# Output stage: z and residual of seven chunks loaded into memory that is dead in the scans' last pass, scale and bias on ScalarE, the product with z on GpSimd

## The diff under test

In the scans' last pass, SyncE loads z and residual of chunks 0 to 6, from the fourth unit of that pass on. They go into `bt` (three slots) and into the half of `u` that the last pass does not read; the other slots, eleven in all, are further parts of that half of `u`. In the output stage y of chunk 0 is issued ahead of the weights. VectorE multiplies both halves with the deviation in one operation (the deviation stays in PSUM, in two alternating banks), ScalarE applies scale and bias, one operation a half, and GpSimd multiplies with z, at the head of its step for chunk k-3.

```diff
+def zx_slots(u, bt):
+    slots = [(bt[0:P, 2 * m], bt[0:P, 2 * m + 1]) for m in range(BT_DEPTH // 2)]
+    for m in range(ZX_DEPTH - BT_DEPTH // 2):
+        at = (L // 2 + m * 4 * NPX) % L
+        slots.append(tuple(u[0:P, at + i * 2 * NPX:at + (i + 1) * 2 * NPX].rearrange("p (h n) -> p h n", h=2) for i in range(2)))
+    return slots
+
+def load_zx(sp, d, zx, zx_loaded, s):
+    px = bass.ds(s * NPX, NPX)
+    for dst, name in zip(zx[s % ZX_DEPTH], ("sz", "x4")):
+        sp.dma_start(dst, d[name].rearrange("b (h p) n -> b p h n", h=2)[0, :, :, px]).then_inc(zx_loaded[s % ZX_DEPTH], DMA)
...
 # scans, SyncE
+                n = x.n - LAST_START - 3
+                if 0 <= n < ZX_EARLY:
+                    if n == 0:
+                        sp.wait_ge(scanned, LAST_START * STATES)
+                        sp.wait_ge(du_ready, LAST_START)
+                        sp.wait_ge(y_begun, ALL[LAST_START].begun)
+                    load_zx(sp, d, zx, zx_loaded, n)
...
 # output stage, SyncE
+            load_y(0)
             for dst, src in loads:
                 sp.dma_start(dst[:], src).then_inc(w_loaded, DMA)
-            for s in range(DEEP):
-                load_y(0, s, s, waits=False)
-                load_zx(0, s, s)
+            for s in range(1, DEEP):
+                load_y(s)
             for s in range(DEEP, 2 * DEEP - 1):
-                load_y(0, s, s - DEEP)
-            image(0, False)
+                load_y(s)
+                load_late(s + ZX_EARLY - DEEP)
+            for s in range(CHUNKS):
+                store(s)
+                if s + 2 * DEEP - 1 < CHUNKS:
+                    load_y(s + 2 * DEEP - 1)
+                if s + ZX_EARLY + DEEP - 1 < CHUNKS:
+                    load_late(s + ZX_EARLY + DEEP - 1)
...
 # GpSimd
+            def times_z(k):
+                pool.wait_ge(affine_done, k.q + 1)
+                pool.wait_ge(zx_loaded[k.q % ZX_DEPTH], (k.q // ZX_DEPTH + 1) * 2 * DMA)
+                nc.gpsimd.tensor_tensor(yz[k.p][:], yz[k.p][:], zx[k.q % ZX_DEPTH][0], ALU.mult).then_inc(yz_ready, 1)
             def step(k):
+                if k.back(3).is_real:
+                    times_z(k.back(3))
                 if k.is_real:
                     sum_y(k)
                 if k.back(1).is_real:
                     sum_squares(k.back(1))
...
 # VectorE
-            def scale(k):
+            def normalize(k):
                 dve.wait_ge(r_ready, k.q + 1)
                 dve.wait_ge(yc_ready, k.q + 1)
-                for h in range(2):
-                    last = nc.vector.scalar_tensor_tensor(yn[k.p][:, h], yn[k.p][:, h], ln_gb[:, h, 0:1],
-                                                          rstd[:, 1, :], ALU.mult, ALU.mult)
-                last.then_inc(yr_done, 1)
+                dve.wait_ge(sq_ready, k.q + 1)
+                r = var_ps[k.i % 2][:].unsqueeze(1).broadcast_to([P, 2, NPX])
+                nc.vector.tensor_tensor(yn[k.p][:], yn[k.p][:], r, ALU.mult).then_inc(yr_done, 1)
-            def times_z(k):
-                dve.wait_ge(yr_done, k.q + 1)
-                dve.wait_ge(zx_loaded[k.p], (k.turn + 1) * 2 * DMA)
-                for h in range(2):
-                    last = nc.vector.scalar_tensor_tensor(yz[k.p][:, h], yn[k.p][:, h], ln_gb[:, h, 1:2],
-                                                          sz[k.p][:, h], ALU.add, ALU.mult)
-                last.then_inc(yz_ready, 1)
             def step(k):
                 if k.back(1).is_real:
                     center(k.back(1))
                 if k.back(2).is_real:
-                    scale(k.back(2))
+                    normalize(k.back(2))
                 if k.back(4).is_real:
                     add_x4(k.back(4))
-                if k.back(2).is_real:
-                    times_z(k.back(2))
...
 # ScalarE
+            def affine(k):
+                act.wait_ge(yr_done, k.q + 1)
+                if k.q >= DEEP:
+                    act.wait_ge(o_ready, k.q - DEEP + 1)
+                for h in range(2):
+                    last = nc.scalar.activation(yz[k.p][:, h], yn[k.p][:, h], ACT.Identity, scale=ln_gb[:, h, 0:1],
+                                                bias=ln_gb[:, h, 1:2])
+                last.then_inc(affine_done, 1)
             def step(k):
                 if k.back(2).is_real:
                     deviation(k.back(2))
                 if k.back(1).is_real:
                     square(k.back(1))
+                if k.back(2).is_real:
+                    affine(k.back(2))
...
 # TensorE, variance; its step stays project(k-3, 0), mean(k), project(k-3, 1), variance(k-1)
-                pe.wait_ge(r_ready, k.q)
-                nc.tensor.matmul(stat_ps[1][:], mean_w[:], sq_sum[:], start=True, stop=True).then_inc(var_ready, 1)
+                if k.q >= 2:
+                    pe.wait_ge(yr_done, k.q - 1)
+                nc.tensor.matmul(var_ps[k.i % 2][:], mean_w[:], sq_sum[:], start=True, stop=True).then_inc(var_ready, 1)
```

More of the change, by code:

```diff
@@ L1881, in scan_units, with selective_scans @@
     return units
-def selective_scans(nc, d):
+OUT_DEPTH = 4
+BT_DEPTH = 6
+ZX_EARLY, ZX_DEPTH = 7, 11
+def zx_slots(u, bt):
[8 more added lines that the diff above has]
+        sp.dma_start(dst, d[name].rearrange("b (h p) n -> b p h n", h=2)[0, :, :, px]).then_inc(zx_loaded[s % ZX_DEPTH], DMA)
+def selective_scans(nc, d, u, bt, zx, zx_loaded):
     with ExitStack() as ctx:
@@ L1904, in selective_scans @@
         DTS_STEPS, BCS_STEPS = 4, 8
-        BT_DEPTH, BT_AHEAD = 6, 4
+        BT_AHEAD = 4
         DTS_ROWS, BT_ROWS = SEGMENTS * 2 * RANK, SEGMENTS * 2 * BY_POOL
@@ L1908, in selective_scans @@
         TURN_AT = [*range(8, 8 + DTS_STEPS), *range(20, 20 + BCS_STEPS)]
-        u = sb("u", [LANES, L])
         y = sb("y", [LANES, L // 2])
@@ L1920, in selective_scans @@
         zero = sb("zero", [LANES, 2])
-        bt = sb("bt", [LANES, BT_DEPTH, BY_POOL, UNIT])
         turn_in = bt[0:DTS_ROWS + BT_ROWS, 0:4].rearrange("p i s x -> p (i s x)")
@@ L1977, in selective_scans @@
         ADDED_BOTH = ALL[TILE_START].added
+        LAST_START = len(ALL) - OUT_UNITS
         U_LOADS = (2, 3)
@@ L2518, in _, with output_projection @@
             walk(body)
-OUT_DEPTH = 4
-def output_projection(nc, d, stored):
+def output_projection(nc, d, stored, zx, zx_loaded):
     with ExitStack() as ctx:
@@ L2546, in output_projection @@
         y = [sb(f"y{p}", [P, 2, NPX]) for p in range(DEEP)]
-        sz = [sb(f"sz{p}", [P, 2, NPX]) for p in range(DEEP)]
-        x4 = [sb(f"x4{p}", [P, 2, NPX]) for p in range(DEEP)]
         yn = [sb(f"yn{p}", [P, 2, NPX]) for p in range(DEEP)]
@@ L2554, in output_projection @@
         sq_sum = sb("sq_sum", [P, NPX])
-        rstd = sb("rstd", [P, 2, NPX])
-        stat_ps = [ps(f"stat_ps{i}", [P, NPX]) for i in range(2)]
+        log_var = sb("log_var", [P, NPX])
+        mean_ps = ps("mean_ps", [P, NPX])
+        var_ps = [ps(f"var_ps{i}", [P, NPX]) for i in range(2)]
         o_ps = [ps(f"o_ps{p}", [P, 2, NPX]) for p in range(2)]
@@ L2561, in output_projection @@
         y_loaded = [sem(f"y_loaded{p}") for p in range(DEEP)]
-        zx_loaded = [sem(f"zx_loaded{p}") for p in range(DEEP)]
         y_summed = sem("y_summed")
@@ L2571, in output_projection @@
         yr_done = sem("yr_done")
+        affine_done = sem("affine_done")
         yz_ready = sem("yz_ready")
@@ L2578, in output_projection @@
         loads = [(ln_gb, d["ln4_gb"]), (w_out, d["w_out"])]
-        zv, x4v, ov = (d[k].rearrange("b (h p) n -> b p h n", h=2) for k in ("sz", "x4", "out"))
+        ov = d["out"].rearrange("b (h p) n -> b p h n", h=2)
         yv = d["ys"].rearrange("(b h p) n -> b p h n", b=1, h=2)
@@ L2607, in _, with load_y, load_late, store @@
         def _(sp):
+            def load_y(s):
+                if s >= DEEP:
+                    sp.wait_ge(yc_ready, s - DEEP + 1)
+                sp.dma_start(y[s % DEEP][:], yv[0, :, :, bass.ds(s * NPX, NPX)]).then_inc(y_loaded[s % DEEP], DMA)
+            def load_late(s):
+                if s >= ZX_DEPTH:
+                    sp.wait_ge(out_ready, s - ZX_DEPTH + 1)
+                load_zx(sp, d, zx, zx_loaded, s)
+            def store(s):
+                sp.wait_ge(out_ready, s + 1)
+                sp.dma_start(ov[0, :, :, bass.ds(s * NPX, NPX)], out[s % DEEP][:]).then_inc(stored[s % DEEP], DMA)
@@ L2608, in _ @@
+            load_y(0)
             for dst, src in loads:
                 sp.dma_start(dst[:], src).then_inc(w_loaded, DMA)
[L2611 to L2640, removed]
-            for s in range(DEEP):
-                load_y(0, s, s, waits=False)
-                load_zx(0, s, s)
-            for s in range(DEEP, 2 * DEEP - 1):
-                load_y(0, s, s - DEEP)
@@ L2677, in _ @@
         def _(dve):
-            dve.wait_ge(w_loaded, DMA * len(loads))
             def center(k):
                 dve.wait_ge(mu_ready, k.q + 1)
-                if not (isinstance(k.j, int) and k.q < DEEP):
```

(64 more changed lines are left out.)

## What the kernel has to compute

```python
y = (ys[:, 0] + ys[:, 2, :, ::-1] + ...)          # sum of the four scan directions
y = _ln_cf(y, out_norm_w, out_norm_b)             # layer norm over the 192 channels
y = y * jax.nn.silu(z)
out = jnp.einsum('cd,bdhw->bchw', out_proj_w, y)
return x + out
```

## Baseline

| what | value |
|---|---|
| time, median of 3 | 3215.44 us (3214.09 to 3216.78) |
| profiled execution, its own time | 3216.51 us |
| span of the slowest core (core 1) | 3214.7 us |
| spans of the eight cores | 3204.4 to 3214.7 us |
| busy share of the span | PE 79%, DVE 86%, ACT 75%, POOL 70% |
| output stage | from about 3090.9 us to the end |
| in it, 3160 to 3180 us: busy of 20 us | PE 18.41, DVE 20.00, ACT 7.90, POOL 10.87; DMA share 1.00 |
| granted TensorE clock | 0.50 in 3090 to 3100, 0.52 in 3100 to 3120, 1.00 in 3120 to 3200 |
| VectorE in it, per chunk | centring 1.21 us, scale 2 x 0.74, bias and z 2 x 1.17, residual 1.21 |
| scans' last pass, 3060 to 3080 us | DMA share 0.07, DVE busy 19.54 of 20 us |

### Its profile

How to read it: one execution, slowest core, us unless ns; L and a number is a source line. 1 busy time by engine, 2 the same in 40 slices (tenths; PEclk the granted TensorE clock), 3 DMA queues, 4 the chain that set the end, 5 groups by cost and what they waited for, 6 DMA issues and landing times. The chain is left out here.

```text
span 3214.7 us, 33051 instructions; the slowest of 8 cores (3204.4 to 3214.7 us)
## 1 busy us (share of the span) xinstructions
PE 2535.1 (79%) x7904; PEld 1167.7 (36%) x7904; DVE 2771.0 (86%) x3243; ACT 2405.2 (75%) x3384; POOL 2261.4 (70%) x1541
## 2 busy tenths in 40 slices
PE   7999997389999977886765888777677877777868
PEld 3544554144445442222221222333113344444322
DVE  5899999689999926998895998999679999899968
ACT  5999998156666646997776889887678899999733
POOL 5889998145545546988765676899447899998643
PEclk9999998599999998997776999999789989899979
DMA  3222220334444424663324451001720234442148
GB/s 102 74 74 76 77 79 26 78 97 99 112 111 102 100 61 117 175 168 100 110 78 86 79 72 28 13 14 33 184 45 7 72 87 90 88 90 44 35 115 218
DMA packets 204382, 274.73 MB, mean 85 GB/s; under 512 B 45725, under 2 KB 95517, under 8 KB 202050
## 3 DMA queue, kind: packets, MB, share of 16 engines
q1 hardware_dynamic: 204194, 272.62, 34.6%
HBM read 166.94 MB, written 105.61 MB: 85 GB/s over the span
## 5 line engine op out<-in xcount | busy, mean ns | idle before, releaser
L2196 POOL TENSOR_TENSOR d_hc<-d_h,d_hc 128x512 f32<-128x512 f32 (+2 forms) x384 | 624.6, 1630 | 208.8 <-DVE d_h L2261 183.5
L2261 DVE TENSOR_TENSOR_SCAN d_h<-d_da,d_h,d_b_ps 128x512 f32<-128x512 f32 x526 | 649.9, 1267 | 8.1 <-issue 1.4
L2473 PE MATMUL d_y_ps<-d_hc,d_ident 128*128 128x256 f32 (+1 forms) x1280 | 494.9, 513 | 46.7 <-POOL d_hc L2196 46.1
L2331 ACT ACTIVATE d_da<-d_dt,d_zero,d_a 128x512 f32<-128x512 f32 x544 | 402.0, 804 | 0.4
L299 POOL TENSOR_TENSOR a_qk<-a_qk,a_prod 128x512 f32<-128x512 f32 x264 | 336.3, 1274 | 49.4 <-ACT a_prod L530 30.4
L2243 DVE TENSOR_TENSOR d_b_ps<-d_b_ps,d_du 128x1024 f32<-128x1024 f32 x272 | 328.7, 1209 | 23.3 <-POOL d_du L2171 16.2
L2342 ACT COPY d_hc<-d_c_ps 128x512 f32<-128x512 f32 (+2 forms) x320 | 239.7, 749 | 112.5 <-PE d_c_ps L2433 110.8
L2473 PEld LDWEIGHTS d_y_ps<-d_hc,d_ident 128*128 128x128 f32 x1280 | 248.4, 206 | 198.0 <-issue 104.9
L349 DVE SCALAR_TENSOR_TENSOR a_acc_ps<-a_raw,a_wdw,a_acc_ps 128x512 f32<-128x512 f32 x462 | 309.6, 746 | 0.0
L956 POOL TENSOR_TENSOR b_hid_low<-b_hid,b_hid_high 128x512 fp32r<-128x512 f32 x96 | 122.4, 1276 | 263.9 <-ACT b_hid L1075 263.8
L2171 POOL TENSOR_TENSOR d_du<-d_dt,d_u 128x512 f32<-128x512 f32 x176 | 248.6, 1412 | 83.0 <-ACT d_dt L2321 58.4
(11 more groups left out here) (234 smaller groups left out, 5517.7 us busy)
## 6 DMA issues: line engine op xcount, KB each, us to landing
d_bt<-dts_turned SPq DMA_DIRECT2D x64, 512.0 KB, 6.9
b_raw<-v SPq DMA_DIRECT2D x64, 288.0 KB, 5.7
a_x_in<-in_x SPq DMA_DIRECT2D x32, 384.0 KB, 3.8
x<-a_x SPq DMA_DIRECT2D x32, 384.0 KB, 3.0
v<-a_v_raw SPq DMA_DIRECT2D x32, 384.0 KB, 4.4
b_x<-x SPq DMA_DIRECT2D x32, 384.0 KB, 4.8
x<-b_x SPq DMA_DIRECT2D x32, 384.0 KB, 3.3
y<-b_y SPq DMA_DIRECT2D x32, 384.0 KB, 3.0
```

The costliest lines, as they stand in the source:

```text
L2196: nc.gpsimd.tensor_tensor(c, states, c, ALU.mult).then_inc(hc_ready, 1)
L2261: nc.vector.tensor_tensor_scan(x.run(h[x.p][:, n]), x.run(da_of(x, n)), x.run(bt_of(x)[:, n - BY_DVE] if by_pool else b_ps[:, n]), initial ...
L2331: nc.scalar.activation(da_of(x, n), dt[x.n % DT_DEPTH][:], ACT.Exp, scale=a[:, o:o + 1], bias=zero[:, 0:1]).then_inc(da_ready, 1)
L2473: last = nc.tensor.matmul(out, ident[:], hc_of(x)[:, state], start=(state == 0 and not (x.o and x.columns)), stop=(state == STATES - 1))
```

## On the chip

The kernel needs nearly the same time, 0.33% more.

The changed kernel is slower: 1.0033 times the kernel before, 95% interval 1.0021 to 1.0046 (medians 3227.9 and 3216.6 us). The profiled execution took 3227.89 us, its slowest core spans 3225.8 us.

A forecast was written before the change was run, and what follows sets the result against it. The prediction took a chain of dependences over two chunks to replace VectorE as the output stage's bound. Its terms, -4.5, +2 and +1.3 us, were given as about -1.5 us, for 3214.0 us, range 3206 to 3220.

The forecast's parts named there:

- a chain of dependences would take over from VectorE: Output stage: the variance-to-variance chain spans two chunks, 12.2 us, so 6.1 us a chunk against 5.92, +2 us.
- the 4.37 us: Output stage, TensorE: time from a projection's start to the next variance matmul, taken from the kernel before.
- GpSimd's product as the strongest danger: Output stage: product takes 3.4 us instead of 2.4, each pair 1 us longer, kernel about 3221 us; slower 0.11.
- The gain at the start: Start of the output stage: y first in the queue, z and residual already there, first projection about 4.5 us earlier.
- The longer way of the last chunk: End of the output stage: the last chunk's way to its projection is longer by about 1.3 us.
- The forecast's three terms: Output stage: start -4.5 us, chain +2 us, last chunk +1.3 us, given as about -1.5 us.
- the early loads cost nothing: Scans' last pass: the loads run beside a DMA share near 0.1 and cost nothing.

## Looking back

### Why the prediction was wrong

**The measured outcome and its cause.** The output stage grew from 118.2 to 127.6 us. Its cause is TensorE's clock. In the changed kernel every pair of chunks has a wait in which TensorE idles 1.57 us for GpSimd's product with z; after 45 of these 48 waits on the eight cores the granted clock falls (0.57 on average from 3144 to 3148 us on core 5), and the five matmuls between a projection's start and the next variance take 6.07 us on core 5 instead of 4.37 us. With one matmul of 256 columns a chunk added, which computes nothing that is used, the idle time in one piece fell to 0.71 us, the clock stayed at 1.00, the same five matmuls took 4.37 us again, and the stage took 116.7 us. So the low clock costs about 10.9 us (127.6 - 116.7), more than the whole loss; with the clock held up the changed arithmetic and loads make the stage 1.5 us shorter than before. Part of the 10.9 us lies at the start: in the first 40 us of the stage the mean granted clock was 0.65 in the changed kernel and 0.69 with the added matmuls. The three waits after which the clock stayed up show the same without any added matmul: those pairs of chunks took 12.11 to 12.12 us, the others 13.81 us or, three of them, 15.5 us.

**That a chain of dependences would take over from VectorE: right.** The forecast had 7.8 us from a variance to the projection that needs it; the trace shows 7.74. It had 4.37 us from there to the next variance, carried over from the kernel before, and so 12.2 us a pair of chunks, +0.16 us a chunk or +2 us in all. With the clock held up the pair takes 12.11 us, in the kernel with the added small matmuls and in the three pairs of the changed kernel itself. The chain at full clock was priced within 1%.

**The failed step: the 4.37 us.** This term was taken over from a kernel in which TensorE ran at the full clock in this stage, with waits of 0.53 us a chunk. The same forecast let TensorE wait more than 1.5 us in every pair (a pair of 12.2 us holds twelve matmuls of 0.86 us, 10.3 us) and did not ask what that does to the clock. The term measured 6.07 us, the pair 13.81 us. That is 1.70 us a pair more; core 5 shows six such falls of the clock between 3130 and 3202 us, so about 10 us (an estimate, 6 x 1.70). The forecast had the kernel 1.5 us faster; by this term it became slower.

**GpSimd's product as the strongest danger: wrong.** The forecast's way to a slower kernel was a product of 3.4 us under contention. It took 2.34 us. GpSimd did not become slower beside the new VectorE work: its addition of the two halves of y took 1.27 us instead of 1.82 us.

**The gain at the start: mis-sized.** The forecast had the first projection 4.5 us earlier. It came 3.1 us earlier between the slowest cores of the two kernels (20.6 us into the stage instead of 23.7 us), but 2.1 us earlier averaged over the eight cores (19.9 instead of 22.0 us). With the new loads and the old arithmetic the stage was 2.1 us shorter than before. The longer way of the last chunk, forecast at +1.3 us, is there: from the last variance to the end of the product with z are 7.8 us (3208.75 to 3216.51) where the kernel before took 6.5 us to its last projection. The forecast's three terms, -4.5, +2 and +1.3 us, add up to -1.2 us and not to the -1.5 us that it gave; beside the miss this is nothing.

**That the early loads cost nothing: right, as far as the stage shows.** The output stage begins at 3087.5 us on average, 3088.2 before. The new arithmetic with the loads of before lengthens the stage by 13.3 us; the new loads with the old arithmetic shorten it by 2.1 us.

**Throughput is not the bound: shown.** With the same operations on the same engines, but product and projection one chunk later, the stage took 114.5 us, with waits of 0.99 us and a clock of 1.00. I had expected 5.3 us a chunk there and measured 5.77; what sets the 5.77 is only read from the rows (GpSimd takes the product behind the sum of squares), not shown by a run.

In the Trainium skill, page "TensorE: Matmul & The Clock Gate", section "A second HAM failure mode: psum-queue depth-cycling", short idle times of TensorE between groups of matmuls, in each turn of a loop, are told of a kernel that cycles through its PSUM banks, and they make the clock swing between its two levels. The trace agrees: with 1.57 us of idle a pair the stretches show 1.00, 0.57 and 1.00 within 14 us.

### What to carry to other kernels

Where work is taken off the pacing engine, write down the chain that will pace next and the idle time it leaves TensorE; if that grows, price the matmuls that lie on the chain at the lower clock too. A slower and a faster clock are two different kernels: here a chain of 12.1 us became one of 13.8 us. One more chunk of lag in the software pipeline costs one step at the end and can take a chain off the pace altogether (127.6 to 114.5 us here). And a stage's own length, averaged over the cores, shows 2 us where the whole kernel's time, set by the slowest core, does not.

### What the runs showed of the hardware that was not expected

- Adding matmuls made the output stage faster: 16 added ones of 512 columns shortened the stage from 127.6 to 116.4 us, 16 of 256 columns to 116.7 us.
- The clock in the steady part was 1.00 with waits of 0.53 us a chunk, 0.71 us a pair or 0.99 us a pair, and fell after 45 of 48 waits of 1.57 us a pair. A single wait of 1.24 us at the start of the pace (3128.72 us, before) did not bring it down either. These are five readings of one loop, not a rule; where the waits are shorter TensorE is also idle for less in all, and no run tells the length of a wait from the sum of the idle time.
- GpSimd's addition of the halves of y took 1.82 us before, beside VectorE's product of two SBUF operands, and 1.27 us after, where each VectorE operation reads one operand from PSUM. With the old arithmetic and the new loads it took 1.82 us, with the new arithmetic and the old loads 1.27 us, so it goes with the arithmetic. The Trainium skill, page "GPSIMD Engine Reference", section "1. Specifications", has the SBUF interfaces of GpSimd shared with VectorE, with contention where a VectorE instruction has two SBUF inputs; the two timelines agree:

The kernel before, timeline near 3150 us:

```profile
3149.95 2.41 DVE L2711 SCALAR_TENSOR_TENSOR e_yz<-e_yn,e_ln_gb,e_sz 96x512 f32<-96x512 f32 x2
3150.00 1.81 POOL L2660 TENSOR_TENSOR e_y_sum<-e_y 96x512 f32<-96x512 f32 x1
```

The changed kernel, timeline near 3142 us:

```profile
3142.52 1.22 DVE L2713 TENSOR_TENSOR e_yn<-e_yn,e_var_ps 96x1024 f32<-96x1024 f32 x1 [1.67 <-ACT e_var_ps L2742]
3142.52 1.27 POOL L2671 TENSOR_TENSOR e_y_sum<-e_y 96x512 f32<-96x512 f32 x1
```
